# A post-norm attention and feed-forward layer: one reciprocal for the two chunks of a group

**Profiler page.** How to read it: one execution, slowest core, us unless ns; L and a number is a source line. 1 busy time by engine, 2 the same in 40 slices (tenths; PEclk the granted TensorE clock), 3 DMA queues, 4 the chain that set the end, 5 groups by cost and what they waited for, 6 DMA issues and landing times.

```text
span 91.2 us, 1739 instructions; the slowest of 8 cores (89.4 to 91.2 us)
## 1 busy us (share of the span) xinstructions
PE 78.1 (86%) x600; PEld 59.5 (65%) x600; DVE 66.2 (73%) x117; ACT 54.0 (59%) x129; POOL 52.8 (58%) x88
## 2 busy tenths in 40 slices
PE   4976249999999999797799999999999999999700
PEld 1212035585688467585688799888898898887500
DVE  1234095699999999999989999429394367857770
ACT  5111565989969869943562675748520965795140
POOL 4230269689599829447826237696804218699650
PEclk9999975999999999999999999999999999999999
DMA  1969898100878910000000000000000000003306
GB/s 34 215 185 209 268 380 283 37 0 0 139 77 144 149 18 4 0 4 7 0 0 0 0 0 7 0 0 0 0 0 7 0 0 0 0 0 122 115 14 216
DMA packets 5736, 6.01 MB, mean 66 GB/s; under 512 B 352, under 2 KB 5216, under 8 KB 5728
## 3 DMA queue, kind: packets, MB, share of 16 engines
q1 hardware_dynamic: 4400, 4.72, 17.8%
q0 software_dynamic: 1328, 1.18, 9.6%
HBM read 6.03 MB, written 1.05 MB: 78 GB/s over the span
## 4 chain that ended last, share of the span: by engine, by line
PE 48%; POOL 11%; DVE 10%; issue 9%; DMA 9%; ACT 6%; SPq 3%; POOLq 1%; DVEq 0%; ACTq 0%
PE ps L441 9%; PE ps L438 9%; DMA xT_in<-x_t 9%; PE ps L455 7%; PE ps L334 4%; PE ps L375 3%; POOL h_l L1067 3%; POOL y_l L1058 3%; DVE cum_kv L784 2%; PE ps L276 2%; PE ps L277 2%; PE ps L370 2%; PE ps L369 2%; PE ps L280 2%; DVE rec L796 2%
## 5 line engine op out<-in xcount | busy, mean ns | idle before, releaser
L796 DVE RECIPROCAL rec<-cum_w 128x256 f32<-128x256 f32 x8 | 13.8, 1731 | 0.0
L1067 POOL TENSOR_TENSOR h_l<-h,h_h 128x512 f16<-128x512 f32 x8 | 9.6, 1215 | 4.6 <-ACT h_h L627 4.6
L856 DVE SCALAR_TENSOR_TENSOR h<-ps,sil_gate 128x512 f32<-128x512 f32 x12 | 8.2, 683 | 5.6 <-PE ps L441 5.6
L620 ACT ACTIVATE sil_gate<-ps 128x512 f32<-128x512 f32 x12 | 7.2, 596 | 7.0 <-PE ps L441 6.8
L441 PE MATMUL ps<-x1T_l,gate_w 128*128 128x256 f16 x48 | 9.2, 273 | 0.0
L441 PE MATMUL ps<-x1T_l,up_w 128*128 128x256 f16 x48 | 9.2, 273 | 0.0
L438 PE MATMUL ps<-x1T_h,up_w 128*128 128x256 f16 x48 | 9.2, 273 | 0.0
L438 PE MATMUL ps<-x1T_h,gate_w 128*128 128x256 f16 x48 | 9.2, 273 | 0.0
L369 PE MATMUL ps<-y_h,swi_hi 128*128 128x256 f16 x32 | 7.6, 273 | 0.6 <-ACT y_h L601 0.6
L455 PE MATMUL ps<-down_w,h_l 128*128 128x256 f16 x48 | 7.5, 273 | 0.3 <-POOL h_l L1067 0.3
L370 PE MATMUL ps<-y_h,swi_lo 128*128 128x256 f16 x32 | 7.6, 272 | 0.0
(11 more groups left out here) (113 smaller groups left out, 224.0 us busy)
## 6 DMA issues: line engine op xcount, KB each, us to landing
x_in<-x SPq DMA_DIRECT2D x4, 256.0 KB, 7.8
qkv_st<-w_qkv_t SPq DMA_DIRECT2D x3, 256.0 KB, 4.7
xT_in<-x_t SPq DMA_DIRECT2D x3, 256.0 KB, 8.6
out<-o_sb SPq DMA_DIRECT2D x3, 256.0 KB, 2.2
swi_st<-w_swiglu_t SPq DMA_DIRECT2D x1, 512.0 KB, 8.7
gate_w<-w_gate_t POOLq DMA_DIRECT2D x1, 384.0 KB, 5.3
up_w<-w_up_t POOLq DMA_DIRECT2D x1, 384.0 KB, 6.8
down_w<-w_down_t POOLq DMA_DIRECT2D x1, 384.0 KB, 5.4
```

What stands on the lines that cost most here:

```text
L620: nc.scalar.activation(sil_gate[:, g % 2, jp], halves(GU_BANKS[k][0]), ACT.Silu, scale=DEQ).then_inc(silgate_ready, 1)
L796: nc.vector.reciprocal(rec[:, g % 2, c, :], cum_w[:, g, c, :]).then_inc(rec_ready, 1)
L856: nc.vector.scalar_tensor_tensor(h[:, g % 2, jp], halves(GU_BANKS[k][1]), DEQ, sil_gate[:, g % 2, jp], ALU.mult, ALU.mult).then_inc(h_read ...
L1067: nc.gpsimd.tensor_sub(h_l[:, g % 2, 2 * jp:2 * jp + 2, :], h[:, g % 2, jp], h_h[:, g % 2, 2 * jp:2 * jp + 2, :]).then_inc(h_lo_pool, 1)
```

**Old kernel.**

| What | us |
|---|---|
| median of 3 runs | 94.42 (93.55 to 95.43) |
| profiled execution, slowest core (the span) | 91.2 |
| TensorE busy | 78.1 (86%) |
| VectorE busy | 66.2 (73%) |
| ScalarE busy | 54.0 (59%) |
| GpSimd busy | 52.8 (58%) |
| reciprocals on VectorE, 8 | 13.8 |

**Computes.**

```python
q, k, v = jnp.split(qkv, 3, axis=-1)
q = rms_norm(q)
k = rms_norm(k)
w = jnp.exp(k)
kv = w * v
w = jnp.cumsum(w, axis=1)
kv = jnp.cumsum(kv, axis=1)
y = kv / (w + 1e-06)
y = jax.nn.sigmoid(q) * y
uv = jnp.einsum('bte,fe->btf', y, w_swiglu)
u, g = jnp.split(uv, 2, axis=-1)
return x + jnp.einsum('btd,ed->bte', u * jax.nn.silu(g), w_out)
```

**Change tried.** For each group GpSimd multiplies the two chunks of the cumulated w into `w_prod`. VectorE takes one reciprocal of that product, `inv`, and multiplies it by chunk 1 to get the reciprocal of chunk 0, and by chunk 0 to get that of chunk 1. The lists of VectorE and GpSimd are reordered around it: the scan of kv now stands ahead of the reciprocal in groups 0 and 1, and the product stands at four places in GpSimd's list.

```diff
+            def inverse_of_product(g):
+                dve.wait_ge(w_prod_ready, g + 1)
+                wait(dve, rec_ready, KC * (g - 1))
+                nc.vector.reciprocal(inv[:, g % 2, :], w_prod[:, g % 2, :]).then_inc(inv_ready, 1)
+
+            def reciprocals_w(g):
+
+                dve.wait_ge(inv_ready, g + 1)
                 wait(dve, y_ready, g - 1)
-                nc.vector.reciprocal(rec[:, g % 2, c, :], cum_w[:, g, c, :]).then_inc(rec_ready, 1)
+                for c in range(KC):
+                    nc.vector.tensor_mul(rec[:, g % 2, c, :], cum_w[:, g, 1 - c, :], inv[:, g % 2, :]).then_inc(rec_ready, 1)
...
             scan_w(0)
-            reciprocal_w(0, 0)
             scan_kv(0)
-            reciprocal_w(0, 1)
+            inverse_of_product(0)
+            reciprocals_w(0)
             numerator(0)
             kv_tiles(1)
             y_product(0)
             scan_w(1)
-            reciprocal_w(1, 0)
             scan_kv(1)
-            reciprocal_w(1, 1)
+            inverse_of_product(1)
+            reciprocals_w(1)
             numerator(1)
...
             scan_w(2)
             scan_kv(2)
-            reciprocal_w(2, 0)
             numerator(2)
-            reciprocal_w(2, 1)
+            inverse_of_product(2)
+            reciprocals_w(2)
...
             scan_w(3)
             kv_tiles(3)
-            reciprocal_w(3, 0)
+            inverse_of_product(3)
             p_product(2)
...
             x1T_lo_part(1)
-            reciprocal_w(3, 1)
+            reciprocals_w(3)
...
+            def w_product(g):
+                pool.wait_ge(cumw_done, KC * (g + 1))
+                wait(pool, inv_ready, g - 1)
+                nc.gpsimd.tensor_mul(w_prod[:, g % 2, :], cum_w[:, g, 0, :], cum_w[:, g, 1, :]).then_inc(w_prod_ready, 1)
...
             rx_rows(1)
+            w_product(0)
+            rqk_tiles(1, 0, TT)
             rx_power(1)
-            rqk_tiles(1, 0, TT)
...
             rqk_tiles(2, 0, TT)
+            w_product(1)
             y_lo_part(0)
...
             y_lo_part(1)
+            w_product(2)
             rqk_tiles(3, 0, TT)
             p_lo_part(0)
             y_product(2)
             y_lo_part(2)
             rstd1_rows(0)
             minus_mean_rstd1(0)
+            w_product(3)
             p_lo_part(1)
```

More of the change, by code:

```diff
@@ L120, in post_ln_layer_kernel @@
         cum_kv = sb("cum_kv", [P, NG, KC, GT])
+        w_prod = sb("w_prod", [P, 2, GT])
+        inv = sb("inv", [P, 2, GT])
         rec = sb("rec", [P, 2, KC, GT])
@@ L187, in post_ln_layer_kernel @@
         num_ready = sem("num_ready")
+        w_prod_ready, inv_ready = sem("w_prod_ready"), sem("inv_ready")
         y_ready, y_hi, y_lo = sem("y_ready"), sem("y_hi"), sem("y_lo")
@@ L791, in scan_kv @@
                 scan(g, cum_kv, KV_BANK, 0.0, kvT_filled, cumkv_done)
-            def reciprocal_w(g, c):
-                wait(dve, cumw_done, KC * g + c + 1)
+            def inverse_of_product(g):
[4 more added lines that the diff above has]
+                dve.wait_ge(inv_ready, g + 1)
                 wait(dve, y_ready, g - 1)
-                nc.vector.reciprocal(rec[:, g % 2, c, :], cum_w[:, g, c, :]).then_inc(rec_ready, 1)
+                for c in range(KC):
+                    nc.vector.tensor_mul(rec[:, g % 2, c, :], cum_w[:, g, 1 - c, :], inv[:, g % 2, :]).then_inc(rec_ready, 1)
             def numerator(g):
```

**After the run.** Run time went up by 3.4%.

The kernel became slower: 96.84 us median (96.63 to 97.31, 4 runs) against 93.98 us for the kernel before in the same comparison. The ratio is 1.0336, with a 95% interval of 1.0273 to 1.0399.

What follows compares the result with a forecast made beforehand. VectorE is busy through most of 24 to 46 us, TensorE's feed-forward bounds from 48 us; only TensorE's 1.73 us idle can be won back. Feed-forward 0.8 us earlier: 94.4 - 0.8 = 93.6 us, range 92.4 to 95.0.

Steps and rivals of the forecast that it cites:

- Two multiplies at 0.7 us together: Per group, they replace one reciprocal of 1.75 us, leaving VectorE 1.0 us less work, 4 us in all.
- in group 1 the product holds `y_l` by 0.7 us: On GpSimd the product stands ahead of y_l, starting it some 0.7 us later; TensorE slips by up to 0.7 us.
- in group 2 y comes 1.2 us earlier: In group 2 of the attention part, y should come about 1.2 us earlier.
- in group 3 VectorE stands idle for a good 1 us: Group 3's product stands behind nmr on GpSimd; the inverse can't begin before about 43.7 us, VectorE idles a good 1 us.
- the feed-forward starts 0.8 us earlier: After group 3's wait, the feed-forward part starts 0.8 us earlier, the whole gain in the sum.
- the last reciprocal's saving: At 54 us, in the feed-forward part, it falls where TensorE has no gap.
- The strongest case named for a slower time: Product holds y_l at group 1, the inverse and p_l at group 3; both 0.7 us TensorE delays stay: 95.8 us.

**Why the prediction was wrong.**

The main cause of the slowdown: in the second of the four groups (group 1) VectorE's multiply of the cumulated w by the inverse, which reads both operands from SBUF, was held for 3.0 us while GpSimd ran three instructions that also read SBUF (3.40 us instead of 0.41), and everything behind it in VectorE's list came later. With one operand of that group's two multiplies taken from PSUM, where TensorE's results stand, and the instructions and their order otherwise as in the changed kernel, the pair took 0.76 us instead of 3.74, and the kernel was at 1.0065 of the kernel before instead of 1.0336. With both operands in SBUF and GpSimd made to wait until the pair was done, it took 0.76 us too.

- Two multiplies at 0.7 us together, the cost put on what replaces a reciprocal, is the step that failed. Three pairs took 0.75 to 0.76 us, close to it, but group 1's took 3.74. The estimate came from a multiply that had started ahead of GpSimd's next instruction; it was used for a place where GpSimd had begun a run of 3.3 us of work. VectorE's work fell by 13.8 - 12.9 = 0.9 us instead of 4. Counted from VectorE's first scan of the cumulated w (median of the eight cores), the numerator of group 1 began 2.04 us later than before; with the PSUM operand it began 0.97 us earlier.
- A reciprocal has one tensor input. Before, one of them ran from 29.21 to 30.93 us, across the same three GpSimd instructions (28.37 to 31.66 us), and took 1.72; all eight took 1.72 to 1.75 us, on every core:

```profile
29.21 1.72 DVE L796 RECIPROCAL rec<-cum_w 128x256 f32<-128x256 f32 x1
...
28.37 1.04 POOL L1028 TENSOR_TENSOR rx<-argx,neg_half 128x4 f32<-128x4 f32 x1
29.39 1.15 POOL L1010 TENSOR_TENSOR xT_l<-xT_in,xT_h 128x512 f16<-128x512 f32 x1
30.51 1.15 POOL L1043 TENSOR_TENSOR wo_lo<-wo_st,wo_hi 128x512 f16<-128x512 f32 x1
```

The change put instructions of a kind that was held in place of instructions of a kind that no run here shows held.
- The page of the Trainium skill "SBUF — State Buffer", section "Who interferes with whom", says that a VectorE instruction with two SBUF inputs contends with a GpSimd instruction that reads SBUF, and that whichever starts first keeps the shared ports for its whole instruction. This trace agrees on which instructions contend: 3.40 us with GpSimd ahead, 0.41 with it at rest. It does not bear out the length: the hold went on through two more GpSimd instructions behind the one that had started first, and in the fourth group (group 3) the pair was not held at all, though a GpSimd power that reads SBUF (`rstd`, 57.50 to 58.20 us) was running when it began at 57.67.
- The trace before held the sign. VectorE's `y` ran from 24.47 to 25.15 us, and a GpSimd addition of 128x4 that started at 24.53 took 0.68 us, where the same addition took 0.20 at 19.75. In the feed-forward part VectorE itself was held: its `h_l`, a remainder with two SBUF inputs, took 1.68 us beside GpSimd's `h_l`, and 0.68 with GpSimd at rest.

```profile
19.75 0.20 POOL L1035 TENSOR_TENSOR argqk<-ssqk,eps_qk 128x4 f32<-128x4 f32 x1
...
24.53 0.68 POOL L1035 TENSOR_TENSOR argqk<-ssqk,eps_qk 128x4 f32<-128x4 f32 x1 [0.93 <-issue]
...
59.40 3.39 POOL L1067 TENSOR_TENSOR h_l<-h,h_h 128x512 f16<-128x512 f32 x3
...
61.65 1.68 DVE L862 TENSOR_TENSOR h_l<-h,h_h 128x512 f16<-128x512 f32 x1
...
67.40 0.68 DVE L862 TENSOR_TENSOR h_l<-h,h_h 128x512 f16<-128x512 f32 x1
```

- That in group 1 the product holds `y_l` by 0.7 us and TensorE waits for it was right: TensorE waited 0.98 us there, where before it had waited under 0.2 us.
- That in group 2 y comes 1.2 us earlier was wrong even without the held multiply. With the PSUM operand VectorE handed over group 2's reciprocals 0.6 us earlier, but y was ready only 0.16 us earlier. Before, GpSimd multiplied out y for the first chunk while VectorE inverted the second; now both chunks come together and their two products of 0.7 us run one after the other. The product of group 2 also stands ahead of `p_l`, the remainder of the gated product, and TensorE waited 1.42 us for that, 0.61 before.
- That in group 3 VectorE stands idle for a good 1 us, waiting for the product on GpSimd, had the mechanism right; the wait was 0.63 us.
- That the feed-forward starts 0.8 us earlier failed therefore also in its small part: with group 1's collision removed by the PSUM operand it started 0.27 us later than before. Part of the time saved, 0.95 us, was lost at once to the same contention, when the next instruction with two SBUF inputs met GpSimd. With the four products alone added to GpSimd, and the old reciprocals, the kernel lost 0.40 us, so VectorE's saved work gave back only some 0.13 us (an estimate, the difference of the two).
- That the last reciprocal's saving, in the feed-forward part, brings nothing was right: 42.2 us in both kernels, though the last reciprocal was 1 us cheaper there.
- The strongest case named for a slower time, 95.8 us through the products' delays of TensorE, had the direction and the wrong cause. With the products alone in place those delays cost 0.4 us.

What stays open: the medians differ by 2.86 us, and the traces explain 2.33 us of it, from the first scan of the cumulated w on. The other 0.5 us is not placed.

**What to carry to other kernels.**

Before trading one slow instruction for several fast ones, look at how many SBUF operands each reads and what the engine beside it runs at that moment: a 0.41 us multiply cost 3.40 us because of where it stood, and a 1.73 us reciprocal had been safe there. A high mean of one group of instructions (791 ns here) is to be split by minimum and maximum before it is believed, since the held instruction counted as busy and no wait was shown. And when two halves of a result are made together, the consumer that worked on the first half during the second loses its overlap.

**What the runs showed of the hardware.**

In the changed kernel VectorE was not let in between GpSimd's instructions. The multiply of group 1, issued 0.16 us into the power `rx` (1.04 us), waited through it, `xT_l` (1.15) and `wo_lo` (1.15), which ran without a gap, and finished 0.28 us after the last one. That is not a rule: with GpSimd made to wait for that multiply, VectorE's `y` was issued 0.24 us before the end of `xT_l`, was let in ahead of `wo_lo` and took 0.79 us instead of 0.68.

A small read on GpSimd can be part of a hold or none. `rx` reads four values per partition and operand, and the multiply issued behind its start did not finish while it ran. A power of two values (`rstd`) had been running for 0.17 us when the pair of group 3 began, and both its multiplies took 0.42 us, on all eight cores:

```profile
57.50 0.70 POOL L1090 TENSOR_TENSOR rstd<-ve,neg_half 128x2 f32<-128x2 f32 x1
...
57.67 0.75 DVE L806 TENSOR_TENSOR rec<-cum_w,inv 128x256 f32<-128x256 f32 x2
```

What decides in either case is open; no run here varied it alone.

Two VectorE multiplies with one operand in PSUM took 0.76 us together under the same run of GpSimd instructions that held the pair from SBUF for 3.74. In the other direction GpSimd's 1.15 us subtraction took 1.60 us behind VectorE's `y`.
